# Middle stages of a four-layer transformer kernel in small steps, with the two halves interleaved

**Trace summary.** How to read it: one execution, slowest core, us unless ns; L and a number is a source line. 1 busy time by engine, 2 the same in 40 slices (tenths; PEclk the granted TensorE clock), 3 DMA queues, 4 the chain that set the end, 5 groups by cost and what they waited for, 6 DMA issues and landing times.

```text
span 822.9 us, 12118 instructions
## 1 busy us (share of the span) xinstructions
PE 719.6 (87%) x4740; PEld 493.5 (60%) x4740; DVE 455.8 (55%) x1391; ACT 284.2 (35%) x510; POOL 65.9 (8%) x85
## 2 busy tenths in 40 slices
PE   5679898998676868679999988889999999999997
PEld 2667676566334443435665655556667866867776
DVE  5557686267695473655677565566543353353432
ACT  1347675431221432213221222226333343343432
POOL 4200010040420000011000000000000000000000
PEclk9659999999677965557999975559999999999999
DMA  4710030500000003000001102000002001100000
GB/s 135 163 50 2 1 145 3 205 1 0 0 1 0 1 0 154 0 1 1 0 1 34 44 2 76 1 1 2 1 2 98 5 1 45 59 1 1 1 14 14
DMA packets 11863, 26.01 MB, mean 32 GB/s; under 512 B 800, under 2 KB 10272, under 8 KB 10784
## 3 DMA queue, kind: packets, MB, share of 16 engines
q1 hardware_dynamic: 11664, 25.12, 9.5%
q10 hardware_dynamic: 144, 0.13, 0.1%
HBM read 18.32 MB, written 0.52 MB: 23 GB/s over the span
## 4 chain that ended last, share of the span: by engine, by line
PE 56%; DVE 11%; ACT 2%; POOL 2%; issue 2%; DVEq 0%; ACTq 0%
PE bank L844 56%; POOL W_scratch L634 1%; POOL RS L588 1%; DVE arena L1791 1%; DVE X L1410 0%; DVE hidden L1774 0%; ACT XT L670 0%; DVE st L1604 0%; DVE W_scratch L1914 0%; DVE W_scratch L1339 0%; DVE W_scratch L1887 0%; DVE W_scratch L1884 0%; DVE W_scratch L1342 0%; DVE arena L1914 0%; DVE W_scratch L1842 0%
## 5 line engine op out<-in xcount | busy, mean ns | idle before, releaser
L670 ACT ACTIVATE hidden<-bank,small 128x512 f32<-128x512 f32 x154 | 104.9, 687 | 150.6 <-PE bank L844 150.6
L844 PEld LDWEIGHTS bank<-arena,hidden 128*128 128x128 f32 x1024 | 118.5, 192 | 12.0 <-issue 12.0
L844 PE MATMUL bank<-arena 128*128 128x512 f32 x256 | 122.7, 614 | 0.1
L844 PE MATMUL bank<-arena,hidden 128*128 128x128 f32 x1024 | 118.4, 275 | 0.0
L844 PE MATMUL bank<-XT,W_scratch 128*128 128x512 f32 x200 | 104.1, 664 | 1.0 <-DVE W_scratch L1896 0.7
L1980 DVE SCALAR_TENSOR_TENSOR W_scratch<-bank,comb,W_scratch 128x128 f32<-128x128 f32 x128 | 36.1, 344 | 105.5 <-PE bank L844 105.4
L844 PEld LDWEIGHTS bank<-W_scratch,hidden 128*128 128x128 f32 x560 | 69.5, 197 | 23.2 <-issue 22.9
L588 POOL TENSOR_TENSOR RS<-VE,mhalf 128x4 f32<-128x4 f32 (+1 forms) x24 | 28.0, 1165 | 677.8 <-DVE VE L1609 334.9
L670 ACT ACTIVATE gated<-bank 128x512 f32<-128x512 f32 x62 | 36.5, 596 | 118.7 <-PE bank L844 117.8
L844 PE MATMUL bank<-W_scratch,hidden 128*128 128x128 f32 x560 | 70.1, 281 | 7.6 <-DVE hidden L1774 7.5
L844 PEld LDWEIGHTS bank<-arena 128*128 128x128 f32 x256 | 45.9, 194 | 43.4 <-issue 42.1
(11 more groups left out here) (231 smaller groups left out, 969.6 us busy)
## 6 DMA issues: line engine op xcount, KB each, us to landing
arena<-w_dram SPq DMA_DIRECT2D x4, 2048.0 KB, 7.8
W_scratch<-w_dram SPq DMA_DIRECT2D x1, 3072.0 KB, 10.4
q<-hidden SPq DMA_DIRECT2D x12, 128.0 KB
W_scratch<-w_dram SPq DMA_DIRECT2D x1, 1536.0 KB, 6.7
k<-W_scratch SPq DMA_DIRECT2D x12, 128.0 KB
q<-W_scratch SPq DMA_DIRECT2D x12, 128.0 KB
W_scratch<-w_dram SPq DMA_DIRECT2D x1, 1344.0 KB, 9.6
small<-small_dram SPq DMA_DIRECT2D x1, 1312.5 KB, 14.9
```

The costliest lines, as they stand in the source:

```text
L670: act.activation(dst, src, func, **kw).then_inc(act_drained, 1)
L844: return pe.matmul(dst, lhsT, rhs, start=start, stop=stop, is_transpose=turn or None, skip_group_check=True)
```

**Timings so far.**

| | before |
|---|---|
| median of the timed runs | 826.95 us (821.49 to 828.42) |
| profiled execution | 824.47 us, span 822.9 us |
| mean granted clock of TensorE | 0.862 |
| TensorE matmul busy | 719.6 us, 87% of the span, 4740 instructions |
| VectorE busy | 455.8 us, 55%, 1391 |
| ScalarE busy | 284.2 us, 35%, 510 |
| GpSimd busy | 65.9 us, 8%, 85 |
| chain that ended last, by engine | PE 56%, DVE 11%, ACT 2%, POOL 2%, issue 2% |

**Task.**

```python
def _mlstm_head(q, k, v, ig, fg, eps=1e-06):          # attention 2, 4 heads of 32
    log_f = jax.nn.log_sigmoid(fg)
    cs = jnp.concatenate([zeros((1, 1)), jnp.cumsum(log_f, axis=0)], axis=0)
    log_d = jnp.where(jnp.tri(s, dtype=bool), (cs - cs.T)[1:, 1:] + ig.T, neg)
    m = jnp.max(log_d, axis=-1, keepdims=True)
    d = jnp.exp(log_d - m)
    c = q @ (k.T / jnp.sqrt(dh)) * d
    n = jnp.maximum(jnp.sum(c, axis=-1, keepdims=True), jnp.exp(-m))
    return c / (n + eps) @ v
...
# attention 3, 16 heads of 8: rotated, scaled q and k; (q k^T * decay, causal) v;
# normed per head, times silu(x g_w + g_b), then a projection
...
def _moe_layer(x, rw, rb, g, b, w1, b1, w2, b2):      # four of these at the end
    probs = jax.nn.softmax(jnp.einsum('bsh,he->bse', x, rw) + rb, axis=-1)
    vals, idx = jax.lax.top_k(probs, K)
    ...
    h = jax.nn.gelu(jnp.einsum('ebsh,ehf->ebsf', xe, w1) + b1[:, None, None, :])
    y = jnp.einsum('ebsf,efh->ebsh', h, w2) + b2[:, None, None, :]
    return jnp.einsum('bse,ebsh->bsh', comb, x[None] + y)
```

**Modification.** The parts of feed-forward 1 (half 1), attention 2, feed-forward 2, attention 3 and the expert layers are cut into small steps (one chunk of an expert, one pair of heads, one stage of a norm), and a written order mixes the steps of the two halves and of neighbouring stages. Attention 3 of half 1 is laid into the first expert layer of half 0. The rings are dealt anew, and a bank now remembers which ring used it last, so that a bank can pass from one ring to another. Attention 2 keeps its gates as eight partitions (two batch rows x four heads) of 256 columns, where they were four partitions of 512; the causal mask is added by TensorE (bfloat16 identity times mask), and ScalarE computes each decay in one activation, with the column as its bias, straight from the bank. The small weights grow by 14 columns, some tiles move, and y, the off-diagonal scores and the norm sums of attention 3 get tiles of their own.

```diff
+def ffn_steps(name, hf, beside):
+    C = CHUNKS[name]
+    out = []
+    for k in range(EXPERTS[name] * C):
+        e = k // C
+        out += [(f"u{k}", name, hf)]
+        if e and k % C == C - 1:
+            out += [(f"y{e - 1}", name, hf)]
+        out += beside.get(k, [])
+    return out + [(f"y{EXPERTS[name] - 1}", name, hf), ("last", name, hf)]
+
+def moe_steps(name, hf, after=None, beside={}):
+    out = []
+    for k in range(L3 * F0):
+        e, c = divmod(k, F0)
+        out += [(f"h{e}{c}", name, hf)]
+        if (e, c) == (0, 3):
+            out += of(name, hf, "ct")
+        if (e, c) == (1, 1):
+            out += of(name, hf, "bias xe2")
+        if (e, c) == (1, 3):
+            out += of(name, hf, "xe3 y0") + (of(*after, "head") if after else [])
...
+        out += beside.get(k, [])
+    return out + of(name, hf, "y3 last")
...
+def quad(k, hf):
+    out = of("att3", hf, f"off{k} diag{2 * k} diag{2 * k + 1}")
+    if k:
+        out += of("att3", hf, f"ret{k - 1}")
+    if k and k % 2 == 0:
+        out += of("att3", hf, f"tok{k // 2 - 1}")
     return out
...
+def middle():
+    a1, b1 = (lambda w: of("ffn1", 0, w)), (lambda w: of("ffn1", 1, w))
+    a2, b2 = (lambda w: of("att2", 0, w)), (lambda w: of("att2", 1, w))
+    a3, b3 = (lambda w: of("att3", 0, w)), (lambda w: of("att3", 1, w))
+    fa, fb = (lambda w: of("ffn2", 0, w)), (lambda w: of("ffn2", 1, w))
+    out = ffn_steps("ffn1", 1, {0: a1("n0"), 1: a1("n1"), 2: a1("n2"), 3: a1("n3") + a2("hx"), 4: a2("hg flog g0 g1"),
+                                5: a2("g2 g3"), 6: a2("g4 g5")})
+    out += a2("em cols rows0 rows1 sc0g0") + b1("n0 n1") + a2("sc1g0") + b1("n2") + a2("rows2 val0g0") + b1("n3")
+    out += a2("rows3 val1g0") + b2("hx") + a2("sc0g1 out0 mv0") + b2("hg flog g0 g1") + a2("sc1g1") + b2("g2 g3")
+    out += a2("val0g1 val1g1") + b2("g4 g5") + a2("out1 mv1 m0") + b2("em cols rows0 rows1")
+    out += a2("m1 m2 m3 m4 m5 n0 n1") + b2("rows2 rows3 sc0g0") + a2("n2 n3") + b2("sc1g0") + fa("hx hl")
+    out += ffn_steps("ffn2", 0, {
+        0: fa("t0"), 1: b2("val0g0") + fa("t1"), 2: b2("val1g0") + fa("t2"), 3: b2("sc0g1"), 4: b2("sc1g1"),
+        5: b2("out0 mv0 val0g1"), 6: b2("val1g1") + a3("k"), 8: b2("out1 mv1 m0"), 9: b2("m1 m2") + a3("v"),
+        10: b2("m3 m4"), 11: b2("m5 n0"), 12: b2("n1 n2"), 13: b2("n3"), 14: fb("hx"), 15: fb("hl t0")})
+    out += ffn_steps("ffn2", 1, {
+        0: fb("t1") + fa("n0 n1"), 1: fb("t2") + fa("n2"), 2: fa("n3"), 3: a3("hx"), 4: a3("hq"), 5: a3("hg gate"),
+        9: quad(0, 0) + quad(1, 0), 10: quad(2, 0), 11: quad(3, 0), 12: quad(4, 0) + quad(5, 0), 13: quad(6, 0),
+        14: quad(7, 0), 15: a3("ret7 tok3")})
+    out += a3("rn0 rn1") + fb("n0 n1 n2") + a3("rn2 rn3") + fb("n3") + a3("rn4 rn5") + b3("hx k hq v")
+    out += a3("rn6 rn7 px pl p0 p1 p2 p3 p4 p5 p6 p7 p8 p9") + b3("hg gate") + of("moe0", 0, "head")
+    return out
+
+def layers():
+    b3 = lambda w: of("att3", 1, w)
+    beside = {2: quad(0, 1), 3: quad(1, 1), 4: quad(2, 1), 5: quad(3, 1), 6: quad(4, 1), 7: quad(5, 1), 8: quad(6, 1),
+              9: quad(7, 1), 10: b3("ret7 tok3"), 11: b3("rn0 rn1 rn2 rn3 rn4 rn5"), 12: b3("rn6 rn7"), 13: b3("px"),
+              14: b3("pl p0 p1 p2 p3"), 15: b3("p4 p5 p6 p7 p8 p9")}
+    out = moe_steps("moe0", 0, None, beside) + of("moe0", 1, "head") + of("moe0", 0, "tail")
...
@@ plan @@
+        if (part, name, hf) == ("hx", "ffn1", 1):
+            rings.update({"a": [0, 1, 5], "d": [2, 3, 4], "s": [7], "o": [6]})
...
+        if (part, name, hf) == ("head", "moe0", 1):
+            rings.update({"a": [0, 1, 4, 5], "d": [2, 3], "o": [6, 7]})
...
@@ decays: VectorE before, ScalarE after @@
-                        for b in range(NB):
-                            t0 = 2 * b
-                            dve.scalar_tensor_tensor(d_[:, b, 0:S], b_[:, b * S:(b + 1) * S], a_tok[hf][:, t0, h:h + 1],
-                                                     addmask, ALU.add, ALU.min)
-                            last = dve.scalar_tensor_tensor(d_[:, b, S:S + P], b_[:, b * S + P:(b + 1) * S],
-                                                            a_tok[hf][:, t0 + 1, h:h + 1], addmask[:, 0:P], ALU.add, ALU.min)
...
+                        for b in range(NB):
+                            last = act.activation(decay[h][:, b, 0:S] if st == 0 else decay[h][:, b, S:S + P],
+                                                  BANK[turn.bank][:, w * b:w * (b + 1)], ACT.Exp,
+                                                  bias=a_tok[hf][:, st, MH * b + h:MH * b + h + 1])
+                        last.then_inc(act_drained, 1)
```

More of the change, by code:

```diff
@@ L63 @@
 NARENA = 3 * 32 * P
[L65 to L76, removed]
[12 rows of a table removed]
[L89 to L105, removed]
-    return out
@@ L238, in plan @@
[L238 to L250, removed]
@@ L251, in plan @@
-        if kind == ("att3", "tail") and hf == 1:
-            use("a", "yt"), use("d", "proj")
+            C = CHUNKS[name]
+            if part == "hx":
+                use("a", "xt")
+            if part == "hl":
+                use("d", "logits")
+            if part[0] == "u":
+                use("a", "gate", *divmod(int(part[1:]), C)), use("d", "up", *divmod(int(part[1:]), C))
+            if part[0] == "y":
+                use("o", "y", int(part[1:]))
+        if name == "att2":
+            if part == "hx":
+                use("a", "xt")
+            if part == "hg":
+                use("d", "gates")
+            if part == "cols":
+                use("d", "cols")
+            if part[:4] == "rows":
+                use("a", "rows", int(part[4:]), 0), use("a", "rows", int(part[4:]), 1)
+            if part[:2] == "sc":
+                for h in range(2):
+                    use("d", "scores", 2 * int(part[4]) + h, int(part[2]))
+            if part[:5] == "val0g":
+                use("s", "outT", int(part[5]))
+            if part[:3] == "out":
+                use("o", "out", int(part[3]))
@@ new lines, in plan @@
+        if name == "att3":
+            if part == "k":
+                use("d", "k"), use("d", "ks")
+            if part == "v":
+                use("a", "v")
+            if part == "hx":
+                use("a", "xt")
+            if part == "hq":
+                use("d", "q"), use("d", "qs")
+            if part == "hg":
+                use("d", "gate")
+            if part[:3] == "off":
+                use("a", "off", int(part[3:]))
+            if part[:4] == "diag":
+                use("d", "diag", int(part[4:]))
+            if part[:3] == "ret" and int(part[3:]) % 2 == 0:
+                use("s", "outT", int(part[3:]) // 2)
+            if part[:3] == "tok":
+                use("o", "out", int(part[3:]))
+            if part == "px":
+                use("a", "yt")
+            if part == "pl":
+                use("d", "proj")
@@ L1200, in _ @@
-                if name == "att3" and part[:4] == "body":
-                    if part == "body1":
+                    b_ = bank(at["d", "gates"])
+                    for b in range(NB):
+                        for k, rhs in enumerate((CT, CT, XT)):
+                            last = mm(b_[0:64, 0:S], gw[:, (k + 1) % 3, MH * (1 - b):MH * (1 - b) + 64],
+                                      rhs[:, hf, b * S:(b + 1) * S], start=(b == 0 and k == 0), stop=(b == NB - 1 and k == 2))
+                    last.then_inc(dve_filled, 1)
@@ new lines, in _ @@
+                if name == "att2" and part == "cols":
+                    b_ = bank(at["d", "cols"])
+                    pe.wait_ge(rows_ready, seen(rows_ready))
+                    pe.wait_ge(em_ready, seen(em_ready))
+                    n = NB * MH
+                    for k, src in enumerate((row[2], row[0])):
+                        for st in range(2):
+                            last = mm(b_[:, (2 * k + st) * n:(2 * k + st + 1) * n], src[:, st * P:(st + 1) * P],
+                                      ident[0:n, 0:n], start=True, stop=True)
+                    last.then_inc(dve_filled, 1)
+                    if hf == 0:
+                        pe.wait_ge(v33_done, 1)
+                        pe.wait_ge(mask16_done, 1)
@@ new lines, in _ @@
+                if name == "att2" and part[:4] == "rows":
+                    h = int(part[4])
+                    sel = few("sel", MH * P).rearrange("p (h m) -> p h m", h=MH)
+                    two = [bank(at["a", "rows", h, st]) for st in range(2)]
+                    mm(two[0][:, :], sel[:, h, :], negrun[hf][:, :, :], start=True)
+                    mm(two[1][:, 0:2 * P], sel[:, h, :], negrun[hf][:, :, P:S], start=True)
+                    for st in range(2):
+                        w = S - P * st
+                        for b in range(NB):
+                            last = mm(two[st][:, w * b:w * b + P], ident16, mask16, start=False, stop=True)
+                        last.then_inc(act_filled, 1)
@@ new lines, in _ @@
```

(149 more changed lines are left out.)

764 lines of the change are left out of this document (275 added, 489 removed), and 16 rows, old and new, of tables (out, special).

**Outcome.** The edit cost 1.4% of the run time.

| | before | after |
|---|---|---|
| median | 824.74 us (4 runs, three of them those above) | 835.62 us (4 runs, 834.95 to 836.85) |
| ratio to before, 95% interval | | 1.014 (1.0109 to 1.0172) |
| profiled execution, span | 824.47, 822.9 us | 835.00, 833.4 us |
| mean granted clock of TensorE | 0.862 | 0.885 |
| TensorE matmul busy | 719.6 us, 4740 | 712.0 us, 4784 |

The kernel is 1.4% slower, although VectorE and TensorE have less busy time and the clock is higher. Where the time went is seen by stretch. These are the changed kernel's stretches, cut where the first matmuls of a stage start (the first cut lies 2 to 3 us ahead of them, in both kernels); columns as in the earlier trace rows.

What follows compares the result with a forecast made beforehand. The prediction took the middle stages to be bound by VectorE-TensorE chains within one half of the tokens, with the low clock accompanying gaps. Terms of 45, 110, 30 and 55 us made 240 for 291, gaining 51: 776 us, range 750 to 803.

Steps and rivals of the forecast that it cites:

- its sum: Second attention to first expert half: the four stage terms give 240 us for 291 us, a gain of 51 us.
- The second attention 75 to about 45 us: Second attention, run beside the previous layer's last steps and the other half: 75 us to about 45.
- comes along with the gaps: Second and third attention: TensorE's low clock, 0.56 and 0.59, accompanies its idle gaps, 20 of 75 and 14 of 80 us.
- taking 13 us of exponents off VectorE: Decay exponents: 32 operations of 479 or 342 ns, about 13 us, leave VectorE.
- The third feed-forward, with what is laid beside it, 101 to about 110 us: Third feed-forward, with third-attention work beside its dense matmuls: 101 us to about 110.
- no engine was full in the 291 us: Second attention to first expert layer, 297 to 588 us: no engine full; TensorE busy 251.6 us, VectorE 176.
- The first expert half 35 to about 55 us: First expert half, with the other half's third attention laid into it: 35 us to about 55.
- The third attention's 80 to about 30 us: Between feed-forward and expert layer: 80 us to about 30, only the norm, gating and projection chain staying open.
- 15 us lost in each of the three dense stretches: Slower case: in-order streams fit badly, 15 us lost per dense stretch, time about 835 us; chance 0.06 for over 1% slower.
- VectorE's steps between a product and its matmul: Slower case, dense stretches: VectorE's extra steps stand between a product and the matmul that waits for it.
- the single output bank: Slower case, dense stretches: the single output bank passes each delay on to TensorE.
- The expert layers behind: Expert layers after the first expert half: already full of matmuls, expected to stay unchanged.

**Why the prediction was wrong.**

**The main cause.** The change was forecast to save 51 us (776 us) and made the kernel 1.4% slower, 835.6 us. Two parts of it cost more than that slowdown. First, the third attention's matmuls were laid beside matmuls of the third feed-forward and of the first expert layer, where TensorE was full, and so taken from the stretch in which TensorE waits for VectorE. Over the three stretches concerned (the second half of the feed-forward, the stretch up to the first expert matmul, the first expert half) TensorE's busy time fell from 149.5 to 133.7 us, but its idle time rose from 18.0 to 43.3 us. With both halves of that attention moved back behind the feed-forward, and all else changed, the kernel took 823.2 us, the time of the kernel before (ratio 0.9999), and TensorE was idle 23.9 us in those stretches (in a traced execution 6 us faster than that). Second, a second row matmul for each head's decays: with that matmul and its mask left out and the decays still on ScalarE, it took 822.8 us, and with the decays put back on VectorE, with one row matmul a head, 825.7 us. With the third attention and the decays both put back it took 815.0 us, 0.9% under the kernel before; so the rest of the change is worth about 7 us. In the prediction's terms it is the overlap that failed: its sum let the chains hide behind the matmuls of an engine that had no room for them, and the added row matmuls it put at nothing.

**The sum itself.** These two losses explain why the kernel became slower. They do not explain the whole miss: with both put back it is still 39 us above the forecast. The forecast was 240 us for stretches in which TensorE was busy 251.6 us (251.5 by the rows), so it could only come true if the matmuls ran at the upper clock in much of the second and third attention and hardly a wait was left: at that clock the prediction put them at about 195 us. From the second attention to the end of the first expert half TensorE was busy 253.3 us before, 246.2 us in the changed kernel and 242.9 us with both parts put back, each time with some 40 us or more of waiting beside it (39.7, 57.8 and 40.8).

**"The second attention 75 to about 45 us": failed, it took 68.** This term rested on two readings. One was that the granted clock of 0.56 "comes along with the gaps", so that work laid into the gaps would lift it. The gaps of the stage as a whole were not closed (TensorE idle 11.7 of 68 us), and its mean clock was 0.55. Where they were closed the clock lagged: TensorE was busy 14.9 of 15 us between 312 and 327 us at 0.50, its lower level. It reached 1.00 between 332 and 337 us and was back at 0.52 in the next 5 us, after a wait of 3.2 us for VectorE. The other reading was that taking 13 us of exponents off VectorE shortens the stage. It did relieve VectorE (24.5 us busy of 68), but the diff also gave each head a second row matmul of 256 columns and mask matmuls, which the prediction did not price at all: 2.90 + 0.60 us at the lower clock, and 0.87 us of waiting ahead of four of the eight, where a head had taken one matmul of about 2 us. With a single row matmul a head the feed-forward started at 354.2 us instead of 366.1. Of the 10.5 us by which the stretch became shorter, nothing is left once the next one is added: it took over the second half's scores and values and grew from 47 to 59 us, and the two together went from 125.5 to 127 us.

**"The third feed-forward, with what is laid beside it, 101 to about 110 us": failed, it took 127.5.** The prediction said that no engine was full in the 291 us. That holds for their average; in these stretches of the kernel before TensorE was busy 95 of 98 us, at a clock of 0.94 and more. Matmuls laid into such a stretch add nearly their full length, though at the upper clock: the scores and values of the third attention's first half added 14.2 us of busy time to the second half of the feed-forward and made it 68.5 us instead of 51; with them moved back it took 47.3 us.

**"The first expert half 35 to about 55 us": the same error, 69.** TensorE had been busy 36 of 37.5 us there, and 19.6 us of matmuls came in. To these the attention's own chain (norm, gate, projection) added a wait of 6.3 us inside the stretch, and 2.5 us at its end.

**"The third attention's 80 to about 30 us" in the open: the size was off, 39.5.** What stays is a chain of VectorE operations with round trips to the other engines, and TensorE waits 7.2, 8.7 and 7.7 us in it. The prediction counted the matmuls' removal as gain and did not ask what would fill their place. In the kernel before, the other half's scores ran beside this chain. Moving only the second half's scores there made it 830.8 us: they came too late for the first two waits, since the first is the norm that their queries come from, and they stood behind the second in the order. In the run that took 823.2 us the first half's scores, which are ready by then, fill the first wait (0.58 us is left of it). The second half's projections and rotations are done beside them, so the first of its scores come in time to fill the second wait (1.40 us is left).

**The way it might be slower.** The prediction named 15 us lost in each of the three dense stretches, with about 835 us as the time. By its own sum that gives 821 us: 45 us lost leave 6 of the 51 us gained. So the time that it named was met by luck. The three stretches became 12, 17.5 and 31.5 us longer, 61 us, of which the sum had planned 29. As reasons it gave VectorE's steps between a product and its matmul, and the single output bank. The first is borne out, but mostly outside the dense stretches: the longest wait, 8.7 us in the open, has 9.7 us in the middle of its chain in which VectorE works on the other half. The second is not: TensorE's waits for the accumulations that empty the output bank come to 3.2 us in the three dense stretches. Of their 61 us, 43.6 are added matmul time and 17.4 added waiting.

**What held.** The expert layers behind stayed as they were (232.9 and 231 us). And the third attention's matmuls did get the upper clock beside the dense ones: its 192 score matmuls took TensorE 13.5 us in place of 22.7. The 7 us that remain with both losses undone come from what else was changed (small steps, the order of the second attention, rings, gates on eight partitions); no run takes these apart.

**What to carry to other kernels.**

Before the terms of a sum are believed, compare it with the busy time of the bound engine: what lies below needs a reason for every microsecond of work that is to go away. Filler belongs in stretches where the bound engine waits: look up its busy time and clock in the receiving stretch first, since work laid into a full one costs nearly its length, and ask what will fill the place it leaves. When work moves from one engine to another, list what the new form adds on the engine that feeds it, and price that at the clock of that stretch. A stretch where a dependent chain stands alone is filled only by work that is ready before the chain ends; work that hangs on the same chain comes too late. And look what else the chain's own engine is told to do between two of its steps.

**What the runs showed of the hardware.**

TensorE stayed at its lower clock for three windows in which it had hardly any gap, rose in the fourth, and fell again behind the next wait. Windows of the changed kernel:

```profile
312.00:317.00 5.00, 4.93 (x18) 2.86 (x20) 3.63 (x16) 0.34 (x1) 1.01 (x1) 0.50 0.00 0
317.00:322.00 5.00, 5.00 (x20) 2.11 (x18) 0.13 (x1) 1.53 (x6) 0.00 (x0) 0.50 0.79 288
322.00:327.00 5.00, 5.00 (x25) 3.23 (x22) 1.21 (x4) 2.03 (x5) 0.00 (x0) 0.50 0.81 344
327.00:332.00 5.00, 5.00 (x20) 2.81 (x18) 1.34 (x5) 0.13 (x1) 0.00 (x0) 0.67 0.00 0
332.00:337.00 5.00, 1.72 (x18) 0.76 (x16) 2.47 (x6) 2.54 (x5) 0.00 (x0) 1.00 0.00 0
337.00:342.00 5.00, 3.67 (x13) 2.92 (x14) 4.07 (x12) 2.24 (x3) 0.00 (x0) 0.52 0.00 0
```

Before them it ran row matmuls of 8 rows and scores of 32 rows, with short waits; the wait between 332.9 and 336.1 us, behind which the clock is low again, is one of 3.2 us for VectorE. Dense 128-row matmuls among the others left the clock at 0.50 between 300 and 327 us, with 24.8 of 27 us busy, and it rose behind 337 us there. The Trainium skill, "TensorE: Matmul & The Clock Gate" (Part 1), says that the clock gate is set according to how busy the array has lately been. The trace agrees in so far as the clock rose after windows without a gap and fell after a wait; but as three windows were as busy at 0.50 as the one in which it rose, the profile's busy share does not tell when it will. Whether the kind of the matmuls (8 or 32 rows) delayed the rise stays open: the run with dense matmuls kept the others beside them.
